# The DMA transpose of a counted block, issued in seven pieces between evacuations on ScalarE

## The chip, the cores and the metric

One Trainium2 chip, one core of it. The metric is device time in microseconds (us) from launch to end; lower is better. Durations below come from one profiled execution, totals from runs.

## The reference

A graph of 6,250 nodes with 64 features and 200,000 edges (sorted by destination; destinations are drawn so that low node numbers have many more edges) goes through four layers, each with a residual and a layer norm:

```python
x = layernorm(x + L0(x, edge features, src, dst))      # attention: softmax over a node's in-edges
x = layernorm(x + L1(edge_index, x))                   # 3 hops, acc of D^-1/2 A D^-1/2 powers
x = layernorm(x + L2(x, edge_index))                   # 1 hop, norm = deg^-1/2[row] * deg^-1/2[col]
x = layernorm(x + L3(x, edge_index))                   # x Wr + b + mean over edges, both directions
```

L0 needs two matrix products for each edge and a gather of the source's projection. The other layers need sums over edges, of the kind segment_sum(x[col], row); the kernel does them as products with a dense matrix of counts (how many edges lead from node a to node b), which it builds once. The last layer needs the counts in both orientations.

## The kernel before

Nodes lie in 49 blocks of 128 (6,272 with padding). The run has three parts: set-up, the edge loop, and the rest (softmax sums, then the hops, which are matmuls with the stored counts).

The edge loop has 50 iterations of four groups (`edge_group`). A group is 8 tiles of 125 edges: SP loads their features (250 KB, L344, and 500 KB, L345) and stores 254 KB of messages (L353); GpSimd gathers eight tiles of projections (L446); TensorE multiplies (L1247, L1248); VectorE combines (L656 to L664).

Into the same loop the building of the counts is threaded. For each half group, VectorE makes one-hot matrices of eight "meetings" (`mark`, L672), and TensorE multiplies them (`meet`, L1267) into windows of 4 nodes by all nodes, two windows (a pair) to a PSUM bank, four banks in turn. TensorE runs its instructions in order, so a match that waits for a free bank holds up the edge matmuls behind it.

ScalarE empties the banks (`catch`). A block of 128 nodes is 16 pairs, steps j = 0 to 15. At each step it waits until a pair is complete, copies the bank into `caught` as f16, 16 minus the count (L1033), does the work of `after` for the block before, waits for its copy, and clears the bank (L1038), which lets TensorE go on. Two `caught` buffers alternate. At the end of the block it issues the store of `caught` to `turning` in DRAM (L1042), and at the head of the next block it loads the sixteen numbers of matches to wait for into its registers.

`after(j, b, ...)` deals with the block before, between the evacuations:

- j = 0 to 6: cap a seventh of `caught` to fp8 (L1065); j = 7: store the result (L1070)
- j = 4 (`TURN_AT`): wait for the store to `turning` (`caught_out`), then issue the DMA transpose of all 6,272 rows of `turning` into `turned` (L1052)
- j = 9 to 15 (`CAP_AT` on): cap a seventh of `turned` (L1077), at j = 9 behind a wait for the transpose; j = 15: store it (L1081)

After the loop the same seven-part work is done for the last block without evacuations, then ScalarE computes an exponential (L1104) for which VectorE waits. A second counting with f16 counts (`raw`) is there for inputs with counts over 16; it isn't run here.

ScalarE's DMAs (L1042, L1052, L1070, L1081) are issued from its own instruction queue, in order with its activations; the engine can still be working on activations already handed to it.

Of the kernel before, what the change touches and what calls it, by code (L numbers as in the profile page):

```python
# [27 lines left out]
PADDED = BLOCKS * LANES  # L28
# [25 lines left out]
HOPS = 5  # L54
MSGW = DIM + 1
GRP = 7
SLOTS8, SLOTS16 = 6, 3
SPLIT = LANES // 8 * 7
ROW_PARTS = (slice(0, SPLIT), slice(SPLIT, ROWS))
# [3 lines left out]
def gnn_kernel(nc, x, x_t, src, dst, ends, edge_k, edge_q, w_in, w_q, w_out, gamma, beta, w_last, b_last, out):  # L63
# [6 lines left out]
    turning = nc.dram_tensor("counts_to_turn", [PADDED, LANES], F16, kind="Internal").ap()  # L70

    counts = nc.dram_tensor("counts", [BLOCKS, LANES, 2, PADDED], F16, kind="Internal").ap()
    counts8 = nc.dram_tensor("capped_counts", [GRP, GRP, LANES, GRP, BGW // 2], F16, kind="Internal").ap()
    counts8_t = nc.dram_tensor("capped_counts_turned", [BLOCKS, LANES, PADDED // 2], F16, kind="Internal").ap()
# [3 lines left out]
    with ctx:  # L78
        def sem(name):
            return ctx.enter_context(nc.semaphore(name))  # L80
# [136 lines left out]
        xs_next = sb("xs_next", [LANES, BLOCKS, 2 * DIM + 1], F16)  # L217
        ztg = sb("ztg", [LANES, GRP * LANES], F32)
        cnt_d = sb("cnt_d", [LANES, BLOCKS], F32)
# [38 lines left out]
            sem("nt_ready"), sem("nt_t"), sem("nt_copied"), sem("nt_mm"), sem("nt_out"))  # L258
        class Count:
            def __init__(self, name):  # L260
                self.marked, self.met, self.free, self.caught_out, self.turned_in, self.t_ready, self.t_out, self.c_ready, self.c_out, self.begun, self.caught = (
                    sem(f"{name}_{what}") for what in ("marked", "met", "free", "caught_out", "turned_in", "t_ready", "t_out", "c_ready", "c_out", "begun", "caught"))
        count, recount = Count("count"), Count("recount")
        built = sem("built")
        lot_in = [sem(f"lot_in{u}") for u in range(SLOTS8)]
# [10 lines left out]
        assert OCTS * OCT >= EDGE_TILES + WINDOWS - 1 and OCTS * OCT <= LISTS * LANES  # L276
        CAP = 16.0
        WIDE = 2 * DIM + 1
        PIECES = 7
        PIECE = PADDED // PIECES  # L280
        CAP_AT, TURN_AT = 9, 4
        xs = (xs_first, xs_next)
        LOTS = GRP * GRP

        def of_group(t, g):
            return t[:, GRP * g:GRP * (g + 1)]

# [15 lines left out]
        def parts_of(stage, width):  # L303

            bank = 3 * (stage % 2)
            if width == WIDE:
                return [(ps[:, bank + q, 0:w * WIDE].rearrange("p (j c) -> p j c", c=WIDE), lambda t, q=q, w=w: t[:, 3 * q:3 * q + w])
                        for q, w in enumerate((3, 3, 1))]
            return [(ps[:, bank:bank + 2, :].rearrange("p k (b c) -> p (k b) c", c=LANES)[:, 0:GRP, :], lambda t: t)]

# [9 lines left out]
        def _(sp):  # L320
# [64 lines left out]
            def load_lot(n):  # L385
                hop, g, lot = n // LOTS, n // GRP % GRP, n % GRP
                if n >= SLOTS8:
                    sp.wait_ge(lot_used, n - SLOTS8 + 1)
                lots = counts8[g, lot, :, :, :].rearrange("p k c -> p (k c)") if hop < HOPS else counts8_t[n - HOPS * LOTS, :, :]
                sp.dma_start(slots8[n % SLOTS8], lots).then_inc(lot_in[n % SLOTS8], 16)  # L390
# [617 lines left out]
        def _(sc):  # L1008
# [12 lines left out]
            def catch(b, s, to, views, raw, first=False):  # L1021

                caught, turned, _, _, capped_t, capped_c = views
                before = caught[:, 1 - s, :, :].rearrange("p h c -> p (h c)")
                _, needs = nc.values_load_multi_w_load_instructions(
                    bass.at_runtime_partition(done_need[0:1, :], b // (LANES // BLOCK_PAIRS))[:, bass.ds((b % (LANES // BLOCK_PAIRS)) * BLOCK_PAIRS, BLOCK_PAIRS)],
                    engines=[mybir.EngineType.Activation], min_val=CREDIT + 1, max_val=OCTS * OCT + CREDIT)
                for j in range(BLOCK_PAIRS):
                    bank = j % BANKS
                    held = ps[:, bank, 0:PAIR]  # L1030
                    nodes = slice(j * 2 * WIN, (j + 1) * 2 * WIN)
                    sc.wait_ge(to.met, needs[j])
                    sc.activation(caught[:, s, :, nodes], held.rearrange("p (n h) -> p h n", h=BLOCKS), ACT.Copy if raw else ACT.Relu,  # L1033
                                  **({} if raw else dict(bias=sixteen[:, 0:1], scale=-1.0))).then_inc(to.caught, 1)
                    if not first:
                        after(j, b - 1, before, to, views, raw)
                    sc.wait_ge(to.caught, b * BLOCK_PAIRS + j + 1)
                    sc.activation(held, held, ACT.Copy, scale=0.0).then_inc(to.free, 1)  # L1038
                sc.wait_ge(to.free, (b + 1) * BLOCK_PAIRS + BANKS)
                if raw:  # L1040
                    sc.dma_start(counts[bass.ds(b, 1), :, 1, :].rearrange("a p c -> (a p) c"), caught[:, s, :, :].rearrange("p h c -> p (h c)")).then_inc(to.t_out, 16)
                sc.dma_start(turning.rearrange("(h l) c -> l h c", l=LANES), caught[:, s, :, :]).then_inc(to.caught_out, 16)  # L1042

            def after(j, b, caught, to, views, raw):

                _, turned, _, _, capped_t, capped_c = views
                if j == TURN_AT:
                    sc.wait_ge(to.caught_out, (b + 1) * 16)
                    if raw:
                        sc.wait_ge(to.c_out, (b + 1) * 16)  # L1050
                    sc.nop().then_inc(to.begun, 1)
                    sc.dma_start(turned, turning, transpose=True).then_inc(to.turned_in, 16)  # L1052
                if raw and j == CAP_AT:
                    sc.wait_ge(to.turned_in, (b + 1) * 16)
                    sc.dma_start(counts[bass.ds(b, 1), :, 0, :].rearrange("a p c -> (a p) c"), turned).then_inc(to.c_out, 16)
                if raw and j == BLOCK_PAIRS - 1:
                    sc.wait_ge(to.t_out, (b + 1) * 16)
                if raw:
                    return
                if j < PIECES:  # L1060
                    if j == 0:
                        sc.wait_ge(to.t_out, (b + 1) * 16)
                        sc.nop().then_inc(to.begun, 1)
                    cols = slice(j * PIECE, (j + 1) * PIECE)
                    ins = sc.activation(capped_t[:, cols], caught[:, cols], ACT.Relu, bias=sixteen[:, 0:1], scale=-1.0, saturate=False)  # L1065
                    if j == PIECES - 1:
                        ins.then_inc(to.t_ready, 1)
                if j == PIECES:
                    sc.wait_ge(to.t_ready, b + 1)
                    sc.dma_start(counts8_t[bass.ds(b, 1), :, :].rearrange("a p c -> (a p) c"), capped_t.bitcast(F16)).then_inc(to.t_out, 16)  # L1070
                if j >= CAP_AT:
                    if j == CAP_AT:
                        sc.wait_ge(to.turned_in, (b + 1) * 16)
                        sc.wait_ge(to.c_out, (b + 1) * 16)
                        sc.nop().then_inc(to.begun, 1)
                    cols = slice((j - CAP_AT) * PIECE, (j - CAP_AT + 1) * PIECE)
                    ins = sc.activation(capped_c[:, cols], turned[:, cols], ACT.Relu, bias=sixteen[:, 0:1], scale=-1.0, saturate=False)  # L1077
                    if j == BLOCK_PAIRS - 1:
                        ins.then_inc(to.c_ready, 1)
                        sc.wait_ge(to.c_ready, b + 1)  # L1080
                        sc.dma_start(counts8[:, bass.ds(b // GRP, 1), :, bass.ds(b % GRP, 1), :].rearrange("g a p k c -> (a p) g (k c)"),  # L1081
                                     capped_c.bitcast(F16).rearrange("p (g c) -> p g c", g=GRP)).then_inc(to.c_out, 16)

            def catch_all(to, views, raw):
                sc.nop().then_inc(to.c_out, 16)
                if not raw:
                    sc.nop().then_inc(to.t_out, 16)
                catch(0, 0, to, views, raw, first=True)
                with sc.Fori(0, BLOCKS // 2) as i:
                    for k in range(2):  # L1090
                        catch(2 * i + 1 + k, 1 - k, to, views, raw)
                last = views[0][:, 0, :, :].rearrange("p h c -> p (h c)")
                for j in range(BLOCK_PAIRS):
                    after(j, BLOCKS - 1, last, to, views, raw)
                sc.wait_ge(to.c_out, 16 * (BLOCKS + 1))
                if not raw:
                    sc.wait_ge(to.t_out, 16 * (BLOCKS + 1))
                sc.nop().then_inc(built, 1)
# [42 lines left out]
            k = 2  # L1141
# [39 lines left out]
            begun = k  # L1181
# [6 lines left out]
            k = begun  # L1188
# [231 lines left out]
```

## Time and profile before

| | us |
|---|---|
| median of 3 runs (4921.45, 4923.23, 4960.19) | 4923.23 |
| the profiled execution's own time | 4937.84 |
| its span, first to last instruction | 4936.0 |
| the edge loop with matches, from the first L1267 to the last | 283 to 3257 |
| TensorE busy in the span | 3590.1 (73%) |
| GpSimd busy | 2367.8 (48%) |
| VectorE busy | 2225.8 (45%) |
| ScalarE busy | 1434.2 (29%) |

Busy shares are means over parts with different limits; the loop takes 60% of the span and is read by itself. PE, DVE, ACT, POOL and SP are TensorE, VectorE, ScalarE, GpSimd and SyncE. "ACTq" rows are what ScalarE's queue issues, and their duration is the time for which the queue is held. Brackets give the idle time ahead of a row and what ended it; "issue" is idle in which the engine waited for nothing that the profile shows.

### The profile page before, as it was taken

Reading aid. Unit: us, or ns where it says so; the run is one execution under the profiler, and the core shown is the slowest. Engines: PE = TensorE matmul, PEld = TensorE weight load, DVE = VectorE, ACT = ScalarE, POOL = GpSimd, SP = SyncE. Lnnn points to the kernel's source line nnn. Section 1 sums busy time; section 2 is a strip of 40 time slices with the busy share of each in tenths; the row PEclk is TensorE's granted clock in tenths of the full one; section 3 lists DMA queues with packets and bytes.
Section 4 is the critical chain, followed back from the end, with each engine's and each line's share of the span. In section 5 each row is a group of like instructions: output and inputs, shape, how many; then the busy total and the mean of one; then the engine's idle time right before and its main releaser. Section 6 shows DMA issues by size and latency. Waiting matters only on the chain. (4 is left out here: it accounts for less than half of the span.)

```text
span 4936.0 us, 75751 instructions
## 1 busy us (share of the span) xinstructions
PE 3590.1 (73%) x24417; PEld 2866.2 (58%) x24418; DVE 2225.8 (45%) x4426; ACT 1434.2 (29%) x2398; POOL 2367.8 (48%) x2029
## 2 busy tenths in 40 slices
PE   2299899899899888888887886830000039999998
PEld 2177667677666666666655664620000029999998
DVE  7345344444444444434343433359997062133204
ACT  0001233344455554555555554530000000000000
POOL 4788777777777666667666665610000700000000
PEclk9755555555555555555555555555555559999999
DMA  4144787987888877887877778766775218788885
GB/s 120 44 116 122 130 172 177 174 189 193 180 193 208 183 192 179 201 186 200 196 171 192 192 193 159 191 173 179 213 216 164 24 40 289 262 292 293 292 285 190
DMA packets 959184, 908.34 MB, mean 184 GB/s; under 512 B 745526, under 2 KB 832598, under 8 KB 953970
## 3 DMA queue, kind: packets, MB, share of 16 engines
q1 hardware_dynamic: 151339, 504.40, 33.0%
q10 hardware_dynamic: 672222, 288.90, 27.4%
q0 software_dynamic: 135472, 112.82, 10.9%
q8 instruction: 121, 1.98, 0.2%
q14 instruction: 30, 0.24, 0.0%
HBM read 558.46 MB, written 267.02 MB: 167 GB/s over the span
## 5 line engine op out<-in xcount | busy, mean ns | idle before, releaser
L446 POOL DMA_INDIRECT rows_mem<-node_projections,gidx x1600 | 2049.6, 1281 | 485.2 <-issue 479.5
L1247 PE MATMUL ps<-w_edge,feats 64*125 64x128 f32 x3200 | 1258.2, 495 | 76.2 <-DVE rows_mem L659 73.3
L1248 PE MATMUL ps<-wq,feats 128*125 128x64 f32 x3200 | 1088.2, 442 | 0.0
L1248 PEld LDWEIGHTS ps<-wq,feats 128*125 128x125 f32 x3200 | 788.8, 308 | 361.8 <-issue 361.7
L1247 PEld LDWEIGHTS ps<-w_edge,feats 64*125 64x125 f32 x3200 | 784.7, 304 | 339.2 <-issue 168.7
L656 DVE TENSOR_TENSOR rows_mem<-ps,rows_mem 125x256 f32<-125x256 f32 x400 | 169.9, 425 | 1669.4 <-PE ps L1248 1475.6
L1267 PE MATMUL ps<-count_mem 128*128 128x196 f16 x3136 | 606.1, 366 | 335.1 <-ACT ps L1038 311.6
L1033 ACT ACTIVATE count_mem<-ps,sixteen 128x392 f16<-128x392 f32 x784 | 452.1, 577 | 1299.9 <-PE ps L1267 958.1
L1267 PEld LDWEIGHTS ps<-count_mem 128*128 128x128 f16 x3136 | 457.4, 150 | 414.5 <-issue 376.5
L1065 ACT ACTIVATE count_mem<-count_mem,sixteen 128x896 fp8e4<-128x896 f16 x343 | 354.3, 1034 | 457.4 <-issue 456.7
L1324 PE MATMUL ps<-mem_a,ring 128*128 128x128 f16 (+1 forms) x7203 | 411.2, 220 | 67.0 <-DVE mem_a L872 67.0
L1324 PEld LDWEIGHTS ps<-mem_a,ring 128*128 128x128 fp8e4 x7203 | 410.8, 98 | 67.2 <-issue 67.2
L672 DVE TENSOR_TENSOR count_mem<-turned_lists,key_no 128x1568 f16<-128x1568 f16 x392 | 379.3, 968 | 49.4 <-PE ps L1267 49.2
L1038 ACT ACTIVATE ps<-ps 128x392 f32<-128x392 f32 x784 | 381.0, 486 | 45.0 <-ACT count_mem L1077 41.4
L1286 PE MATMUL ps<-ident,seg 125*65 125x125 f32 x1 | 0.5, 472 | 510.8 <-DVEq L765 510.8
L1077 ACT ACTIVATE count_mem<-count_mem,sixteen 128x896 fp8e4<-128x896 f16 x343 | 353.9, 1033 | 26.1 <-DMA count_mem<-counts_to_turn 25.4
L745 DVE TENSOR_TENSOR_SCAN seg<-keep_on,seg 125x80 f32<-125x80 f32 x1300 | 356.5, 358 | 0.1
L477 POOL DMA_INDIRECT agg<-running_sums,last_i x49 | 48.8, 996 | 602.3 <-DMA running_sums<-seg 587.7
L1286 PEld LDWEIGHTS ps<-ident,seg 125*65 125x65 f32 x1 | 0.2, 183 | 510.9 <-DVEq L765 510.9
L897 DVE SCALAR_TENSOR_TENSOR node_mem<-ps,node_mem 128x192 f32<-128x192 f32 (+2 forms) x70 | 29.9, 434 | 566.8 <-ACT node_mem L1138 566.8
L1324 PE MATMUL ps<-xs_next,ring 128*128 128x128 f16 x4802 | 273.5, 220 | 5.1 <-issue 5.1
L1324 PEld LDWEIGHTS ps<-xs_next,ring 128*128 128x128 fp8e4 x4802 | 273.2, 98 | 5.2 <-issue 5.2
(223 smaller groups left out, 2241.2 us busy)
## 6 DMA issues: line engine op xcount, KB each, us to landing
ring<-capped_counts SPq DMA_DIRECT2D x245, 784.0 KB, 4.5
feats<-in_edge_q SPq DMA_DIRECT2D x200, 500.0 KB, 5.4
counts_to_turn<-count_mem ACTq DMA_DIRECT2D x49, 1568.0 KB, 14.7
feats<-in_edge_k SPq DMA_DIRECT2D x200, 250.0 KB
messages<-msg_mem SPq DMA_DIRECT2D x200, 227.5 KB
seg<-messages SPq DMA_DIRECT2D x20, 2275.0 KB
running_sums<-seg ACTq DMA_DIRECT2D x20, 2275.0 KB
capped_counts_turned<-count_mem ACTq DMA_DIRECT2D x49, 784.0 KB
```

The source lines that it names most:

```text
L446: gp.indirect_dma_start(gat[:, u, j, :], None, table, bass.IndirectOffsetOnAxis(ap=gidx[:, u, j:j + 1], axis=0), bounds_check=last_node, o ...
L656: v.tensor_tensor(kv, pv[:, :, :, DIM:2 * DIM], gv[:, :, :, DIM:2 * DIM], ALU.add).then_inc(edge_step, 1)
L672: ins = v.tensor_tensor(one_hot[:, s, :, :, :], values[:, bass.ds(o * OCT, OCT)].rearrange("p (q k) -> p q k", k=2).unsqueeze(2).to_broadc ...
L745: ins = v.tensor_tensor_scan(seg[:, u, :, c], keep_on[:, bass.ds(g * RUN, RUN)], seg[:, u, :, c], 0.0 if first else seg[:, (u - 1) % RING, ...
L1033: sc.activation(caught[:, s, :, nodes], held.rearrange("p (n h) -> p h n", h=BLOCKS), ACT.Copy if raw else ACT.Relu, **({} if raw else dic ...
L1038: sc.activation(held, held, ACT.Copy, scale=0.0).then_inc(to.free, 1)
L1065: ins = sc.activation(capped_t[:, cols], caught[:, cols], ACT.Relu, bias=sixteen[:, 0:1], scale=-1.0, saturate=False)
L1077: ins = sc.activation(capped_c[:, cols], turned[:, cols], ACT.Relu, bias=sixteen[:, 0:1], scale=-1.0, saturate=False)
L1247: pe.matmul(o[:, 0:2 * DIM], kf[h * DIM:(h + 1) * DIM, u, c * ROWS:(c + 1) * ROWS], w_edge[h * DIM:(h + 1) * DIM, :], start=True, stop=True)
L1248: m = pe.matmul(o[:, 2 * DIM:3 * DIM], qf[:, u, t * ROWS:(t + 1) * ROWS], wq[:, :], start=True, stop=True)
L1267: pe.matmul(windows[:, bass.ds(places[q], KEYS)], in_lane[:, s, q // 2, :, q % 2], in_key[:, s, q // 2, :, q % 2], start=False, stop=False ...
L1324: m = pe.matmul(tile_of(stage, s, width), slot[:, j, s * LANES:(s + 1) * LANES], xs[k % 2][:, b0 + j, 0:width], start=(lot == 0 and j == 0 ...
```

## The change

The one transpose of 6,272 rows at j = 4 becomes seven of 896 rows, one at each of the steps 4 to 10. Each has a semaphore of its own, and the capping of a seventh at step j >= 9 waits for that seventh alone. A bump of `begun` that was made once at j = 9 is now made at each of the steps 9 to 15.

```diff
+PIECES = 7
+PIECE = PADDED // PIECES
...
-                self.marked, self.met, self.free, self.caught_out, self.turned_in, self.t_ready, ...
+                self.turned_in = [sem(f"{name}_turned_in{k}") for k in range(PIECES)]
...
                     sc.nop().then_inc(to.begun, 1)
-                    sc.dma_start(turned, turning, transpose=True).then_inc(to.turned_in, 16)
-                if raw and j == CAP_AT:
-                    sc.wait_ge(to.turned_in, (b + 1) * 16)
+                if TURN_AT <= j < TURN_AT + PIECES:
+                    rows = slice((j - TURN_AT) * PIECE, (j - TURN_AT + 1) * PIECE)
+                    sc.dma_start(turned[:, rows], turning[rows, :], transpose=True).then_inc(to.turned_in[j - TURN_AT], 16)
+                if raw and j == TURN_AT + PIECES:
+                    for k in range(PIECES):
+                        sc.wait_ge(to.turned_in[k], (b + 1) * 16)
...
                 if j >= CAP_AT:
+                    sc.wait_ge(to.turned_in[j - CAP_AT], (b + 1) * 16)
                     if j == CAP_AT:
-                        sc.wait_ge(to.turned_in, (b + 1) * 16)
                         sc.wait_ge(to.c_out, (b + 1) * 16)
-                        sc.nop().then_inc(to.begun, 1)
+                    sc.nop().then_inc(to.begun, 1)
                     cols = slice((j - CAP_AT) * PIECE, (j - CAP_AT + 1) * PIECE)
                     ins = sc.activation(capped_c[:, cols], turned[:, cols], ACT.Relu, bias=sixteen[:, 0:1], scale=-1.0, saturate=False)
```

## Rows read from the trace of the kernel before

**Rows 1.** The page: TensorE's busy time, its 40 slices, and the granted clock

```profile
PE 3590.1 (73%) x24417; PEld 2866.2 (58%) x24418; DVE 2225.8 (45%) x4426; ACT 1434.2 (29%) x2398; POOL 2367.8 (48%) x2029
...
PE   2299899899899888888887886830000039999998
...
PEclk9755555555555555555555555555555559999999
```

**Rows 2.** Busy time by stretch, at the loop's start and near its end

```profile
283.00:1200.00 917.00, 863.00 (x3119) 641.96 (x3119) 423.82 (x781) 273.30 (x448) 713.99 (x601) 0.50 0.70 158
...
2800.00:3200.00 400.00, 311.93 (x1119) 227.42 (x1118) 153.49 (x282) 213.25 (x352) 248.51 (x210) 0.50 0.82 186
```

**Rows 3.** Who waited for whom, whole span: us in total, times, longest

```profile
ACT count_mem L1033 <- PE ps L1267: 958.1, 211, 249.2
...
ACT count_mem L1065 <- issue: 456.7, 49, 25.8
...
ACT count_mem L1033 <- issue: 341.9, 41, 9.1
...
PE ps L1267 <- ACT ps L1038: 311.6, 113, 18.4
...
ACT count_mem L1077 <- DMA count_mem<-counts_to_turn: 25.4, 10, 5.5
```

**Rows 4.** Timeline of ScalarE in one block: start us, us, engine, line

```profile
2432.51 0.39 ACTq L1042 DMA_DIRECT2D counts_to_turn<-count_mem  x1
...
2447.17 1.04 ACT L1065 ACTIVATE count_mem<-count_mem,sixteen 128x896 fp8e4<-128x896 f16 x1
2447.82 7.35 ACTq L1052 DMA_TRANSPOSE count_mem<-counts_to_turn  x1
...
2448.52 0.58 ACT L1033 ACTIVATE count_mem<-ps,sixteen 128x392 f16<-128x392 f32 x1
2455.22 1.04 ACT L1065 ACTIVATE count_mem<-count_mem,sixteen 128x896 fp8e4<-128x896 f16 x1 [6.12 <-issue]
...
2457.05 1.03 ACT L1065 ACTIVATE count_mem<-count_mem,sixteen 128x896 fp8e4<-128x896 f16 x1
...
2460.21 0.57 ACT L1033 ACTIVATE count_mem<-ps,sixteen 128x392 f16<-128x392 f32 x1
2460.81 0.48 ACT L1038 ACTIVATE ps<-ps 128x392 f32<-128x392 f32 x1
...
2463.76 0.59 ACT L1033 ACTIVATE count_mem<-ps,sixteen 128x392 f16<-128x392 f32 x1 [1.47 <-PE ps L1267]
...
2481.86 0.39 ACTq L1042 DMA_DIRECT2D counts_to_turn<-count_mem  x1
```

**Rows 5.** DMAs on the tile counts_to_turn: duration of issue, ns min/median/max

```profile
L1042 ACTq DMA_DIRECT2D counts_to_turn<-count_mem x49: 393/394/466, 490.9 to 3259.5; - x49
L1052 ACTq DMA_TRANSPOSE count_mem<-counts_to_turn x49: 5816/8321/26268, 530.4 to 3270.0; - x49
```

**Rows 6.** DMA rate, 3268 to 3280 us, in slices of 0.3 us

```profile
GB/s 218 218 218 217 126 0 0 0 0 0 29 186 172 265 291 272 280 281 290 290 290 290 290 290 290 290 290 290 290 290 122 0 0 0 0 0 0 0 209 418
```

**Rows 7.** TensorE's waits for L1038 at a transpose: first and last of 34

```profile
671.34 1.49 PE L1267 MATMUL ps<-count_mem 128*128 128x196 f16 x8 [6.99 <-ACT ps L1038]
...
3236.35 0.83 PE L1267 MATMUL ps<-count_mem 128*128 128x196 f16 x4 [1.22 <-ACT ps L1038]
```

**Rows 8.** Timeline of VectorE behind the loop

```profile
3291.48 0.99 DVE L726 TENSOR_SCALAR keep_on<-mem_c 125x1600 f32<-125x1600 f32 x1 [7.51 <-ACT mem_a L1104]
```

**Rows 9.** Timeline of GpSimd over parts of three groups

```profile
2867.23 0.48 POOL L444 COPY gidx<-src_mem 125x8 int32 x1 [4.55 <-DVE rows_mem L659]
...
2879.00 1.26 POOL L446 DMA_INDIRECT rows_mem<-node_projections,gidx  x1 [0.30 <-issue]
...
2884.56 0.47 POOL L444 COPY gidx<-src_mem 125x8 int32 x1 [4.30 <-DVE rows_mem L659]
...
2897.78 0.48 POOL L444 COPY gidx<-src_mem 125x8 int32 x1 [0.18 <-DVE rows_mem L659]
```

More of the change, by code:

```diff
@@ L260, in __init__ @@
             def __init__(self, name):
-                self.marked, self.met, self.free, self.caught_out, self.turned_in, self.t_ready, self.t_out, self.c_ready, self.c_out, self.begun, self.caught = (
-                    sem(f"{name}_{what}") for what in ("marked", "met", "free", "caught_out", "turned_in", "t_ready", "t_out", "c_ready", "c_out", "begun", "caught"))
+                self.turned_in = [sem(f"{name}_turned_in{k}") for k in range(PIECES)]
+                self.marked, self.met, self.free, self.caught_out, self.t_ready, self.t_out, self.c_ready, self.c_out, self.begun, self.caught = (
+                    sem(f"{name}_{what}") for what in ("marked", "met", "free", "caught_out", "t_ready", "t_out", "c_ready", "c_out", "begun", "caught"))
         count, recount = Count("count"), Count("recount")
@@ L278, in gnn_kernel @@
         WIDE = 2 * DIM + 1
-        PIECES = 7
-        PIECE = PADDED // PIECES
         CAP_AT, TURN_AT = 9, 4
```

## The prediction

> **What bounds the kernel now.** I read the page first: TensorE is at work for 3590 us of the 4936, and from the third to the twenty-seventh slice it is 80 to 90% busy at a granted clock of 0.5, the 1.2 GHz level [rows 1]. That stretch is the edge loop, 283 to 3257 us. After it come a chain on VectorE and the hops, which the change doesn't touch, so the question is only how long the loop lasts. By stretch [rows 2], TensorE is busy 863 of 917 us at the start of the loop but 312 of 400 near its end, while ScalarE goes from 273 of 917 to 213 of 400. No engine fills up, yet something takes TensorE's time as the blocks get cheaper for it.
>
> The waits say what [rows 3]: TensorE waited 311.6 us, 113 times, for L1038, the clearing of a bank by ScalarE. ScalarE in turn waited 958.1 us for TensorE's matches, but it also stood 456.7 us ahead of L1065 and 341.9 us ahead of L1033 with nothing to wait for but its own queue ("issue"). The reader is to see two engines that hold each other up: four banks go round, ScalarE copies and clears each, and when its queue stands still for longer than TensorE takes to fill the free banks, TensorE stops, and with it the edge matmuls queued behind the waiting match.
>
> One block shows where [rows 4]. From one L1042 (2432.51) to the next (2481.86) is 49.4 us. At its head some 8.3 us pass (341.9 by 41, rows 3): a DMA is issued and the sixteen bounds are loaded. Then the transpose holds the queue from 2447.82 for 7.35 us, and the next activation, L1065, comes after 6.12 us of idle: what had been handed to the engine before (up to the L1033 of 2448.52) hides 1.2 us. ScalarE waits for TensorE three times in that block, 5.6 us (the first 1.47); TensorE stalls 7.0 us in it.
>
> How long is an issue of the transpose, and why? 5.8 us at least, 8.3 in the median, 26.3 at most [rows 5], and 10.1 in the mean of its 49 rows. In the last block nothing else moves; the issue takes 5.82 us and the data flow at 290 GB/s [rows 6], where 1,605,632 bytes take 5.5 us and end about 1 us behind the issue. So even the fastest issue lasts as long as its data, and in the long ones SP's loads of features share the DMA engines. The issue is held to the pace of the transfer; what the instruction itself costs lies under that and isn't visible.
>
> Now the size of the prize. I sorted the 113 rows of the timeline in which TensorE waits for L1038 by what ScalarE was doing [rows 7]: 34 waits (the first 6.99 us, the last 1.22) overlap an issue of the transpose or the 2.5 us behind it, together 177 us; 32 belong to the head of a block, 84 us; 47 others, most of 0.87 us, are the catching up behind one of the two, 50 us, of which about 17 follow a transpose.
>
> **The change part by part.** First the budget of a block, over the 48 periods between L1042s (2768.6 us). Without ScalarE's waits for TensorE in them (565.5), its idle at the transpose (444.9) and its wait at L1077 (25.4), 1732.8 us, 36.1 a block, are its own work and the head. With the transpose and that wait it needs 45.9. TensorE, its stalls taken out, needs 40 to 47 us a block from the 25th on and more before. So in the late blocks ScalarE needs as much as TensorE, and its longest halts exceed what four banks buffer.
>
> Removed: one issue of median 8.3 us, whose idle is 9.3 us a block (444.9 by 48).
>
> Added: seven issues, at steps 4 to 10. A piece has 224 KB, 0.8 us of data at 290 GB/s. Its issue is bounded below by the plain DMA of the same queue, 0.39 us, and above, if it didn't shrink at all, by 5.8 [rows 5]. The part that follows the pace of the data should shrink with them, so I take 0.39 + 5.82/7 = 1.2 us. What of it shows on ScalarE? In the block above the transpose began 0.65 us behind the start of an L1065 [rows 4], with 1.2 us of cover left; where no capping (1.03 us) precedes, some 0.5 us of cover are left. Steps 8 and 9 are such, as steps 7 and 8 cap nothing: 2 x (1.2 - 0.5) + 5 x 0 = 1.4 us of idle a block. The six added bumps of a semaphore and six added waits are some 0.5 us a block by my estimate: twelve at 0.04, the L1038 of 2460.81 following 0.03 us behind the end of the L1033 it waits for.
>
> Waits: step 9 now waits for piece 0, step 15 for piece 6, each five steps behind its issue. A step with capping is 1.8 us (L1065 at 2455.22 and 2457.05), so 9 us for 0.8 us of data. Queued behind such a wait are the capping, the clearing of the bank and so TensorE; with SP's bursts in between I allow 1 us a block. The wait for the block's store (`caught_out`) stays where it is; L1070 is now issued between pieces and may wait behind one, as it did behind the whole.
>
> ScalarE's need becomes 36.1 + 1.4 + 0.5 + 1 = 39 us, below TensorE's 40 to 47, and outside the head it is nowhere still for over 1 us. The 177 + 17 us of stalls go. Not all stay gone: in the last 20 blocks the margin is only 1 to 4 us, and ScalarE will sometimes be behind when a head comes; I give back 1 us for each, 20 us. The head's 84 us and the rest stay. In the last block the transpose stands on the path: VectorE waits 7.51 us for the exponential, which ScalarE reaches only behind its stores [rows 8]; with L1065 and two cappings under the pieces I take 3 us off (between 5 off and 3 added).
>
> Sum: -177 - 17 + 20 - 3 = -177 us. The profiled execution took 4937.84 us (span 4936.0) and would take 4761. It lies 14.6 us above the median of the runs, which becomes 4923.2 - 177 = **4746 us**.
>
> A rule against the change: the trace shows the whole transpose at 290 GB/s [rows 6], and the Trainium skill (DMA: Bandwidth & Descriptors, Rules for kernel authors) asks for 1 MiB and more in a DMA for full bandwidth; the whole is above that, a piece below. The same page's section on the anatomy of one DMA gives about 2 us fixed for each; seven not overlapped would by that estimate put 12 us on the last landing.
>
> **The rivals.** *The pieces are blocked as the whole was* (17 in 100). The queue holds only part of a transpose ahead of its data, as the issue ends about 1 us before them. Spread over 12 us, the pieces meet one of SP's bursts in nearly every block. If the blocked time stays, 10.1 us and seven times 0.39 make 12.8, of which 5 x 1.2 + 2 x 0.5 = 7 are hidden: 5.8 us of idle where 9.3 were, and 62% of the stalls stay. Gain 0.38 x 194 = 74 us: 4849. For it speaks the spread from 5.8 to 26.3 us; against it, that a seventh of the data at a time should find room.
>
> *GpSimd takes over* (7 in 100). From the copy at 2867.23 to the end of the eighth gather at 2880.26 are 13.03 us [rows 9]; TensorE's group without a stall is 13.22 us (2884.56 to 2897.78, where GpSimd waited only 0.18). Gathers 5% slower in a denser loop would cost 196 x (0.65 - 0.19) = 90 us: 4836. Against it: over the whole loop GpSimd still waits for TensorE's pace.
>
> *Slower* (9 in 100): an issue of a transpose is mainly a price per instruction. At c us a piece the idle is 5(c - 1.2) + 2(c - 0.5), and ScalarE needs 36.6 + 7c - 7; that is today's 45.9 at c = 2.3. Slower by over 1% takes 2 us more in each of some 25 late blocks, c = 2.6. At c = 5.8 the need is 70 us; the 42 blocks that are shorter now, 53.6 us on average, grow by 16.5, and the time is 4923 + 690 = 5613. Against it speaks only that the fastest issue equals the time of its data.
>
> *It changes nothing* (7 in 100): spread out, the transfer lasts longer, each landing comes late, and the idle moves from L1065 to L1077, at the same length. 4920.
>
> **How the numbers follow.** My forecast has 60 in 100, with 4700 to 4800 as its own range: the lower end if a piece costs 0.4 us and stalls at the head shrink with it, the upper if 70 us are given back. Within 1%, 49 us, is about what a measurement of this kernel can't tell from no change. Faster than that are the forecast and nine tenths of the first two rivals: 0.81. Within it the last rival and the rest of those two, 0.10; slower 0.09. The range of 8 in 10 leaves out the last two rivals and 4 in 100 of tails: 4690 to 4880.
>
> **What would show it.** Right: some 343 issues of 1.0 to 1.4 us in place of 49 of 8; the idle ahead of L1065 from 457 us to below 100; TensorE's waits for L1038 from 312 us to some 130, most of them at heads; the loop's end near 3083. Wrong: pieces of 2 us and over, or a spread of them up to many; hundreds of us of waits for the transpose's DMA ahead of L1077; VectorE waiting for gathers in mid-loop; head stalls that grow well past 84 us.

## The result, and the profile after

| | before, us | after, us |
|---|---|---|
| median | 4925.49 (4 runs, 4921.45 to 4960.19) | 4737.86 (4 runs, 4730.09 to 4747.45) |
| profiled execution (span) | 4937.84 (4936.0) | 4730.09 (4728.3) |
| first to last match in the loop | 283.2 to 3256.8 | 283.3 to 3052.1 |

The ratio is 0.96, with a 95% interval of 0.9563 to 0.9637: 188 us off the median, where 177 were forecast. Of the 207.7 us between the two spans, 204.7 lie inside the loop. The rest of the program is as long as it was, to within 3 us.

The page of the kernel after, its busy times, the slices of TensorE and the granted clock, beside [rows 1]:

```profile
PE 3579.2 (76%) x24417; PEld 2871.5 (61%) x24418; DVE 2223.4 (47%) x4426; ACT 1449.7 (31%) x2398; POOL 2386.7 (50%) x2029
...
PE   2199999989999999999988889700000249999998
...
PEclk9755555555555555555555555555555569999999
```

TensorE does the same work in less time; its nines now reach to the end of the loop. Who waited for whom (us in total, times, longest), beside [rows 3]:

```profile
ACT count_mem L1034 <- PE ps L1271: 943.9, 248, 249.5
...
DVE rows_mem L657 <- DMA rows_mem<-node_projections,gidx: 376.2, 59, 21.3
...
ACT count_mem L1034 <- issue: 350.0, 42, 9.5
...
POOL gidx L445 <- DVE rows_mem L660: 165.3, 125, 7.3
...
PE ps L1271 <- ACT ps L1039: 124.5, 58, 6.9
ACT count_mem L1081 <- issue: 102.2, 83, 6.1
ACT ps L1039 <- issue: 98.4, 67, 2.5
...
ACT count_mem L1069 <- issue: 53.3, 73, 7.2
```

L1034, L1039, L1069 and L1081 are the L1033, L1038, L1065 and L1077 of before. TensorE's waits for the clearing of a bank fall from 311.6 us to 124.5. Sorted as in the prediction, the share of the transpose falls from 177 us to 2.3 (2 waits), that of the head rises from 84 to 98 (37 waits) and the catching up falls from 50 to 24. ScalarE's idle at the issues falls from 456.7 us ahead of one line to 102.2 + 98.4 + 53.3 = 253.9 us ahead of three, three quarters of it in bits of under 2 us. The issues themselves, beside [rows 5]; the piece takes 1.17 us at least, 1.19 in the median, 6.55 at most, and the first of the two answers' columns of times is ns:

```profile
L1055 ACTq DMA_TRANSPOSE count_mem<-counts_to_turn x343: 1165/1194/6550, 530.2 to 3074.7; - x172
L1043 ACTq DMA_DIRECT2D counts_to_turn<-count_mem x49: 393/393/463, 491.0 to 3054.8; - x49
```

One block on ScalarE's timeline, beside [rows 4]:

```profile
2307.78 0.39 ACTq L1043 DMA_DIRECT2D counts_to_turn<-count_mem  x1
2316.65 0.59 ACT L1034 ACTIVATE count_mem<-ps,sixteen 128x392 f16<-128x392 f32 x1 [8.89 <-issue]
...
2322.57 1.04 ACT L1069 ACTIVATE count_mem<-count_mem,sixteen 128x896 fp8e4<-128x896 f16 x1
2322.79 1.20 ACTq L1055 DMA_TRANSPOSE count_mem<-counts_to_turn  x1
2323.50 0.49 ACT L1039 ACTIVATE ps<-ps 128x392 f32<-128x392 f32 x1
...
2328.82 0.59 ACT L1034 ACTIVATE count_mem<-ps,sixteen 128x392 f16<-128x392 f32 x1 [1.19 <-PE ps L1271]
2328.82 1.17 ACTq L1055 DMA_TRANSPOSE count_mem<-counts_to_turn  x1
2330.04 1.04 ACT L1069 ACTIVATE count_mem<-count_mem,sixteen 128x896 fp8e4<-128x896 f16 x1 [0.63 <-issue]
...
...
2331.53 0.45 ACTq L1074 DMA_DIRECT2D capped_counts_turned<-count_mem  x1
...
2332.14 2.09 ACTq L1055 DMA_TRANSPOSE count_mem<-counts_to_turn  x1
2332.49 0.58 ACT L1034 ACTIVATE count_mem<-ps,sixteen 128x392 f16<-128x392 f32 x1
2334.34 0.48 ACT L1039 ACTIVATE ps<-ps 128x392 f32<-128x392 f32 x1 [1.26 <-issue]
```

The first piece costs nothing: the engine still has its L1069 to do. The piece of 2328.82 is issued when ScalarE has just waited for TensorE (1.19 us), so nothing is in hand to cover it, and 0.63 us show; but ScalarE is then ahead of TensorE, and no bank is late. The piece of 2332.14 shows 1.26 us; it stands at a step without capping, right behind ScalarE's own store of the capped block (L1074). In this block TensorE waits for a clearing only at the head, behind the 8.89 us: 3.18 and 0.87 us. The halts at the pieces are short enough for the four banks.

### The profile page after: what moved, and what is told of

It is laid out like the page before. It is cut to its first block and busy times, and to the rows that moved or that the text cites. A ratio compares the mean times of both kernels' runs of the same rounds, so it can differ in the third digit from the quotient of the medians.

```text
span 4728.3 us, 76339 instructions
## 1 busy us (share of the span) xinstructions
PE 3579.2 (76%) x24417; PEld 2871.5 (61%) x24418; DVE 2223.4 (47%) x4426; ACT 1449.7 (31%) x2398; POOL 2386.7 (50%) x2029
## 5 line engine op out<-in xcount | busy, mean ns | idle before, releaser
L447 POOL DMA_INDIRECT rows_mem<-node_projections,gidx x1600 | 2075.9, 1297 | 480.1 <-issue 467.5
L1034 ACT ACTIVATE count_mem<-ps,sixteen 128x392 f16<-128x392 f32 x784 | 452.5, 577 | 1293.9 <-PE ps L1271 943.9
L1271 PE MATMUL ps<-count_mem 128*128 128x196 f16 x3136 | 600.2, 367 | 143.3 <-ACT ps L1039 124.5
L1271 PEld LDWEIGHTS ps<-count_mem 128*128 128x128 f16 x3136 | 468.8, 154 | 205.8 <-issue 167.5
L1039 ACT ACTIVATE ps<-ps 128x392 f32<-128x392 f32 x784 | 380.0, 485 | 152.1 <-issue 98.4
L1081 ACT ACTIVATE count_mem<-count_mem,sixteen 128x896 fp8e4<-128x896 f16 x343 | 354.4, 1035 | 108.7 <-issue 102.2
L1069 ACT ACTIVATE count_mem<-count_mem,sixteen 128x896 fp8e4<-128x896 f16 x343 | 355.2, 1037 | 54.3 <-issue 53.3
```

Source lines behind the costliest of these rows:

```text
L447: gp.indirect_dma_start(gat[:, u, j, :], None, table, bass.IndirectOffsetOnAxis(ap=gidx[:, u, j:j + 1], axis=0), bounds_check=last_node, o ...
L1271: pe.matmul(windows[:, bass.ds(places[q], KEYS)], in_lane[:, s, q // 2, :, q % 2], in_key[:, s, q // 2, :, q % 2], start=False, stop=False ...
```

## The experiments

All are edits of the kernel after or before. Their times are medians, in us, with the ratio to runs of the kernel before on the same chip.

### Seven pieces, all at step 4

```diff
-                if TURN_AT <= j < TURN_AT + PIECES:
-                    rows = slice((j - TURN_AT) * PIECE, (j - TURN_AT + 1) * PIECE)
-                    sc.dma_start(turned[:, rows], turning[rows, :], transpose=True).then_inc(to.turned_in[j - TURN_AT], 16)
+                if j == TURN_AT:
+                    for k in range(PIECES):
+                        rows = slice(k * PIECE, (k + 1) * PIECE)
+                        sc.dma_start(turned[:, rows], turning[rows, :], transpose=True).then_inc(to.turned_in[k], 16)
```

> The seven pieces with their seven semaphores, but all issued at step 4, one behind the other. My theory (the gain comes from spacing: a piece finds room in the queue only when the one before has drained, and its issue hides behind activations): the seven issues together hold the queue for 8 us or more in each block, the idle ahead of the next L1065 is 7 us and more a block, TensorE's waits for ScalarE's clearing come back to 250 to 350 us and the time to 4880 to 4960 us. Rival (the gain comes from the finer semaphores, or from smaller transfers as such): 4740 to 4800 us.

Measured: 5022, ratio 1.0205 (1.0155 to 1.0254). That is some 2% slower than before. One block of it, and its waits:

```profile
2487.16 1.20 ACTq L1056 DMA_TRANSPOSE count_mem<-counts_to_turn  x1
2488.38 8.25 ACTq L1056 DMA_TRANSPOSE count_mem<-counts_to_turn  x6
2496.68 1.04 ACT L1070 ACTIVATE count_mem<-count_mem,sixteen 128x896 fp8e4<-128x896 f16 x1 [8.02 <-issue]
```

```profile
ACT count_mem L1070 <- issue: 549.4, 49, 20.9
...
PE ps L1272 <- ACT ps L1039: 402.6, 119, 15.6
```

Seven pieces, their semaphores and their sizes are all there, and the gain is not: TensorE waits 402.6 us. The spacing is what gains. My ranges of the time and of the waits (250 to 350 us) were both too low: I had expected the kernel before back. But from the first issue to the end of the seventh it takes 9.3 us at least and 11.4 in the median, where the whole transpose took 5.8 and 8.3. A piece right behind another takes 1.31 us at least, the first of them 1.19.

### Four pieces of 1568 rows, fourteen of 448

```diff
+TURNS = 4
+TURN = PADDED // TURNS
...
+                if TURN_AT <= j < TURN_AT + 2 * TURNS and (j - TURN_AT) % 2 == 0:
+                    k = (j - TURN_AT) // 2
+                    rows = slice(k * TURN, (k + 1) * TURN)
+                    sc.dma_start(turned[:, rows], turning[rows, :], transpose=True).then_inc(to.turned_in[k], 16)
...
-                    sc.wait_ge(to.turned_in[j - CAP_AT], (b + 1) * 16)
+                    for k in range(-(-(j - CAP_AT) * PIECE // TURN), -(-(j - CAP_AT + 1) * PIECE // TURN)):
+                        sc.wait_ge(to.turned_in[k], (b + 1) * 16)
```

With fourteen, `TURNS = 14` and two pieces are issued at each of the steps 4 to 10.

> Four pieces of 1568 rows at steps 4, 6, 8 and 10. If a piece costs a fixed part of about 0.4 us and the rest by its rows (theory), the least issue is 1.7 to 1.9 us; if the 1.17 us of a piece of 896 rows is mainly a price per instruction (rival), it stays at 1.2 to 1.3 us. The time: 4735 to 4770 us by the theory, with a little more idle at each piece but fewer pieces; the rival gives 4715 to 4740.

> Fourteen pieces of 448 rows, two at each of the steps 4 to 10. Theory (0.4 us fixed plus 0.77 us per 896 rows): the least issue is about 0.78 us, fourteen are 11 us a block in place of 8.3, idle grows by some 2 us a block in the late blocks and the time is 4745 to 4775 us. Rival (a price per instruction of 1.1 to 1.2 us): 16 us a block, ScalarE needs 6 to 8 us more in each block, and the time is 4800 to 4860 us.

Measured: four pieces 4738, ratio 0.9624 (0.9566 to 0.9682), like seven; fourteen 4786, ratio 0.9707 (0.9668 to 0.9747). Their issues, first of the four, then of the fourteen:

```profile
L1058 ACTq DMA_TRANSPOSE count_mem<-counts_to_turn x196: 1247/1690/8599, 531.4 to 3084.6; - x196
```

```profile
L1058 ACTq DMA_TRANSPOSE count_mem<-counts_to_turn x686: 1132/1287/5945, 530.5 to 3141.7; - x172
```

At the least 1.13 us for 448 rows, 1.17 for 896 and 1.25 for 1568: some 0.1 us for a thousand rows on top of 1.1 us for the instruction. The rival of both expectations is right about the least price, and mine (0.4 us and the rest by rows) falls. For the time of fourteen pieces both ranges missed: 4786 lies above mine (4745 to 4775) and below the rival's (4800 to 4860). The larger piece is held up more often: 68 of the 196 take over 2 us, where 60 of 343 do in the kernel after, and its median is 1.69 us. Carried on to 6,272 rows the slope would give 1.7 to 1.8 us, an extrapolation; the other 4 us of the 5.8 are then, by my estimate, the wait for the data. At fourteen pieces TensorE's waits are 186.0 us, 60 of them at issues, and ScalarE waits for TensorE only 698.1 us where the kernel after has 943.9: its slack is being used up.

### SP's loads made small, before and after

From the second iteration of the edge loop on, SP loads only the first 125 columns of each feature tile. The matmuls do the same work on columns loaded earlier, so this kernel leaves out most of the features. GpSimd's gathers and SP's stores stay.

```diff
+            half_row = TILES // 2 * ROWS
...
+                    w = half_row if first else ROWS
+                    w2 = 2 * w if first else ROWS
-                    sp.dma_start(kf[:, u, :], edge_k[bass.ds(g, 1), :, :] ...
-                    sp.dma_start(qf[:, u, :], edge_q[bass.ds(g, 1), :, :] ...
+                    sp.dma_start(kf[:, u, 0:w], edge_k[bass.ds(g, 1), :, 0:w] ...
+                    sp.dma_start(qf[:, u, 0:w2], edge_q[bass.ds(g, 1), :, 0:w2] ...
```

> The kernel before, but from the second iteration of the edge loop on SP loads only the first 125 columns of each feature tile, 125 KB a group in place of 750 KB; the matmuls then read old columns, so the numbers are left wrong and the work the same. Theory (the long issues of the transpose are those in which SP's loads share the DMA engines): all 49 issues lie between 5.8 and 9 us, none over 10; TensorE's waits for the clearing of banks fall from 312 us to between 170 and 230. Rival (the length of an issue has nothing to do with SP's loads): median 8.3 us, maximum over 20 us as before.

> The changed kernel with the same small loads. Theory: the 60 of 343 piece issues over 2 us vanish, nearly all take 1.17 to 1.3 us, the idle at the pieces falls from 241 us to about 130, and TensorE's waits fall from 124.5 us only by 10 to 30, as they are the head's. Rival (pieces over 2 us come from the transposes themselves, one waiting for the one before): some 60 stay.

Measured, one execution each: 4795 for the kernel before so edited, 4697 for the kernel after. Their issues and TensorE's waits, first of the edited kernel before, then of the edited kernel after:

```profile
L1056 ACTq DMA_TRANSPOSE count_mem<-counts_to_turn x49: 5774/7160/10675, 529.2 to 3131.1; - x49
...
PE ps L1271 <- ACT ps L1042: 200.8, 95, 6.9
```

```profile
L1059 ACTq DMA_TRANSPOSE count_mem<-counts_to_turn x343: 1165/1183/3147, 529.4 to 3041.3; - x172
...
PE ps L1275 <- ACT ps L1043: 114.6, 56, 7.0
```

The whole transpose's longest issue falls from 26.3 us to 10.7 (I had expected none over 10) and the least stays at 5.8. So the long issues are collisions with SP's loads; whether the two meet in the DMA engines or already in the issuing is not separated. The floor fits the pace of the data, 5.5 us. The collisions cost the kernel before 111 us of TensorE's waits (311.6 to 200.8), most of them at the transpose (177 to 71), and the kernel after 10. The change gains 98 us here where it gains 188 with full loads, and 86 us of TensorE's waits (200.8 to 114.6) where it takes off 187. So about half of its gain is that ScalarE no longer waits out a collision; this is an estimate, as each of these two kernels ran once and four executions of the kernel before lie up to 39 us apart.

Of the pieces over 2 us, 60 before the edit, 38 stay (none over 3.2). The idle at issues falls from 253.9 to 181.5 us, over the 48 periods from 241 to 169, where I had expected 130. I was wrong in laying all of them to SP. The trace shows where they are: 33 of the 38, and 31 of the 60, are the one piece of a block, at step 8, that is issued right behind ScalarE's own store of the capped block (784 KB). Its median issue is 2.14 us in the kernel after and 2.12 with small loads. That isn't the whole cause either: with the bounds loaded in four (next section) only 10 of 62 long pieces are that one, so it stays open what exactly holds a piece up there.

### The bounds of a block loaded four at a time

```diff
-                _, needs = nc.values_load_multi_w_load_instructions( ... BLOCK_PAIRS)], ...)
                 for j in range(BLOCK_PAIRS):
+                    if j % BANKS == 0:
+                        _, needs = nc.values_load_multi_w_load_instructions( ... + j, BANKS)], ...)
...
-                    sc.wait_ge(to.met, needs[j])
+                    sc.wait_ge(to.met, needs[j % BANKS])
```

> The changed kernel, with the sixteen bounds of a block loaded into registers four at a time, at steps 0, 4, 8 and 12, in place of all at the head of the block. Theory (what is left of TensorE's waits for ScalarE, 124.5 us, is nearly all the halt at the head, because it is longer than the banks buffer, not because ScalarE has too much to do): the waits fall below 50 us and the time to 4640 to 4690 us. Rival (a load has a fixed cost of some 2 us, so four add 4 to 6 us of work to each block and ScalarE's need becomes the bound of the late blocks): no gain or a loss, 4730 to 4800 us.

> The kernel before, with the bounds loaded four at a time as in the run before this one, and the transpose still whole. If a halt at the transpose and a halt at the head cost TensorE separately, its waits fall from 312 us by the 84 at the head and the time by 70 to 110 us, to 4815 to 4860. If the two halts are coupled (ScalarE enters the transpose already behind because of the head), the transpose's share shrinks too and the time falls below 4800.

Measured: on the kernel after 4675, ratio 0.9472 (0.9424 to 0.9521); on the kernel before 4978, ratio 1.0104 (1.0074 to 1.0134), that is 1% slower, by an interval that excludes no change. Who waited in the first:

```profile
ACT count_mem L1035 <- issue: 147.4, 118, 3.5
ACT count_mem L1070 <- issue: 140.1, 82, 7.1
...
PE ps L1272 <- ACT ps L1040: 45.8, 34, 4.1
```

and in the second:

```profile
ACT count_mem L1066 <- issue: 581.4, 49, 27.7
...
ACT count_mem L1034 <- issue: 127.8, 81, 3.4
...
PE ps L1268 <- ACT ps L1039: 303.5, 78, 15.0
```

The head was what the kernel after had left: its waits go from 124.5 to 45.8 us. On the kernel before the head's share of the waits falls from 84 to 5.5 us, but that of the transpose rises from 177 to 261, which neither of my two cases had. One block shows why that share rose:

```profile
2447.88 0.39 ACTq L1043 DMA_DIRECT2D counts_to_turn<-count_mem  x1
...
2462.97 6.97 ACTq L1053 DMA_TRANSPOSE count_mem<-counts_to_turn  x1
2469.98 1.04 ACT L1066 ACTIVATE count_mem<-count_mem,sixteen 128x896 fp8e4<-128x896 f16 x1 [9.52 <-issue]
```

The store to `turning` lands 14.9 us after its issue in the median. With the short head ScalarE comes to step 4 earlier, waits there for it, and goes from that wait straight into the 7 us of issue, 9.52 us of idle in one. So nothing was gained; why 1% was lost is shown only in part. In the profiled execution TensorE's waits for ScalarE are 8 us less than before, but its idle ahead of matches without a releaser is 38.6 us where it was 19.3, and this execution is the fastest of the four, 28 us under their median.

### Where the transpose starts, with the bounds in four

`CAP_AT, TURN_AT = 9, 4` becomes 9, 6 or 9, 5; the third run has four pieces at steps 6, 8, 10 and 12, the fourth the whole transpose at step 6.

> The changed kernel with the bounds loaded four at a time, and the seven pieces issued at steps 6 to 12 in place of 4 to 10. In the run with the bounds in four alone, the short head made ScalarE reach step 4 before the block's store had landed (34 waits, 106.6 us). Theory: two steps later the store has landed, those waits fall below 20 us, TensorE's waits from 45.7 to 15 to 30 us, and the time to 4635 to 4665 us. Rival (the cappings now come only three steps behind their piece, about 5 us, against a landing of 4.9 us in the median and 9.7 at most, so ScalarE waits at L1082 instead): 100 us and more of such waits, and the time 4670 to 4720.

> As the run before, but the pieces at steps 5 to 11. Theory: most of the waits for the store vanish, with four steps left between a piece and its capping: 4640 to 4670 us, within 15 us of the pieces at steps 6 to 12. Rival (the landing of pieces decides): this one is the faster by 20 us and more.

> Four pieces of 1568 rows at steps 6, 8, 10 and 12, bounds loaded four at a time. The price of an issue has turned out to be mainly fixed, 1.13 us for 448 rows, 1.17 for 896, 1.25 for 1568 at the least, so four pieces cost 5 us a block where seven cost 8. Theory: as ScalarE has no slack to spare only in the late blocks, this gives 0 to 20 us against seven pieces. Rival (the larger piece fills the queue's room and is blocked more often): 10 to 30 us slower than seven.

> The kernel before with the bounds in four and the whole transpose at step 6. The kernel before with the bounds in four at step 4 was 1% slower than before, as I read it because ScalarE then waited at step 4 for the store's landing (372 us in 31 waits) with the banks filling up, and went into the long issue behind. Theory: at step 6 that wait is gone, the idle ahead of the issue falls, and the time falls to 4830 to 4890 us, its transpose stalls (about 180 us) remaining. Rival (the whole transpose, starting later, lands after its cappings want it): waits at the first L1078 grow to over 150 us, and the time stays at 4920 to 4980.

| pieces, first step | us | ratio (95%) | TensorE's waits for ScalarE |
|---|---|---|---|
| 7, step 4 (the run above) | 4675 | 0.9472 (0.9424 to 0.9521) | 45.8 |
| 7, step 5 | 4663 | 0.9463 (0.9428 to 0.9498) | 48.0 |
| 7, step 6 | 4703 | 0.9516 (0.9489 to 0.9544) | 102.8 |
| 4, step 6 | 4727 | 0.9543 (0.9495 to 0.959) | 119.8 |
| whole, step 6 | 4875 | 0.9863 (0.9826 to 0.9899) | 244.3 |

ScalarE's waits for the transpose's data, of seven pieces from step 6, of seven from step 5 and of four from step 6:

```profile
ACT count_mem L1082 <- DMA count_mem<-counts_to_turn: 88.5, 53, 5.6
```

```profile
ACT count_mem L1082 <- DMA count_mem<-counts_to_turn: 36.4, 29, 6.2
```

```profile
ACT count_mem L1086 <- DMA count_mem<-counts_to_turn: 232.5, 77, 12.3
```

From step 6 the capping comes three steps behind its piece and waits for it; the rival was right there in kind, and so it was about step 5, which is 40 us faster (the two intervals just touch). Four larger pieces wait more still, 232.5 us, so fewer issues gain nothing when a piece must also land soon; the 24 us that they take longer lie within the intervals. For the whole transpose the wait for the store does go (from 581.4 to 481.8 us ahead of L1066), and the time falls into the range of my theory, though its cappings wait 163.3 us for the data as the rival had it. Seven pieces from step 5 with the bounds in four are the fastest kernel of the study, 5.4% under before, but their interval overlaps that of step 4.

## Why the prediction was right, and which of its steps were not

**The bound.** Right. TensorE's waits for ScalarE were forecast to fall from 311.6 to some 130 us, and are 124.5. That the transpose's share of 177 us would go is right (2.3 left), and the run with all pieces at step 4, which keeps the count and loses the spacing, has 402.6.

**The price of a piece.** The mechanism was wrong and the number right by luck. The sum of 1.2 us is what was measured (1.17 to 1.19), and the way to it is wrong. I took 0.39 us for the instruction and 0.83 for the data; it is 1.1 for the instruction and hardly anything for the rows. A seventh of the time of the data happens to add up to the same; for fourteen pieces the working gave 0.78, and 1.13 came. The "slower" rival named the right mechanism at the wrong size: a price per instruction it is, but of 1.1 us, under its break-even of 2.3.

**The idle that shows.** Forecast 1.4 us a block; over the 48 periods it is 241.2 us, 5.0 a block. Two things failed: the cover of 1.2 us is not there when ScalarE has just waited for TensorE (the 0.63 us of 2330.04), and 60 of 343 pieces take over 2 us, half of them right behind ScalarE's own store. With the added semaphore work (36.1 to 36.8 us, where 0.5 was forecast) and next to nothing for landings (6.3 us in all, where 48 were allowed), ScalarE's need is 41.9 us a block, not 39. It cost little: the share of the transpose in TensorE's waits is 2.3 us, as these halts are short and, in the block shown, come while ScalarE is ahead.

**What is given back.** I gave back 20 us in the late blocks. The head's waits rose by 14 us, and the catching up fell by 26, where 17 were forecast. Together the stalls fell by 187.1 us, where 174 were forecast.

**Outside the stalls.** The loop lost 17.6 us more than its stalls. Of these 10.4 are TensorE's own busy time in the loop (2613.8 to 2603.4 us for the same matmuls, whose ends are modelled), 4.7 idle of the matches without a releaser (19.3 to 14.6) and 1.5 waits of the edge matmuls for VectorE (22.9 to 21.4); 1 us is left. No step of the forecast covered them, and in part they are scatter: the two profiled executions lie 20 us further apart than the two medians. In the last block, where I took 3 us off, nothing is gained: from the last match to VectorE's L726 it was 34.7 us [rows 8], and it is 35.1:

```profile
3052.11 0.83 PE L1271 MATMUL ps<-count_mem 128*128 128x196 f16 x4 [0.42 <-ACT ps L1039]
...
3087.22 0.99 DVE L727 TENSOR_SCALAR keep_on<-mem_c 125x1600 f32<-125x1600 f32 x1 [7.94 <-ACT mem_a L1108]
```

With no evacuations in between, the pieces stand close behind one another there: 10.6 us from the first issue to the end of the last, where the whole took 5.8.

**The rivals.** The first one kept 62% of the stalls, some 120 us, and 2.3 are left. But its idle, 5.8 us a block, is nearer to the measured 5.0 than my 1.4; it fails in taking the stalls to shrink only in step with the idle. Of my signs of being wrong one came in part: VectorE waits for gathers 376.2 us where it was 193.3, though not in mid-loop but in its first 700 us (311.5 where it was 158.7). GpSimd's own waits fell from 382.7 to 165.3 us. So that reserve is being eaten, without yet costing: the edge matmuls' waits for VectorE didn't grow. The DMA share over 1200 to 2000 us is now 0.94, by this row (us, busy us of PE, PEld, DVE, ACT and POOL, clock, DMA share, GB/s), where it was 0.84:

```profile
1200.00:2000.00 800.00, 767.72 (x2766) 567.54 (x2764) 374.68 (x691) 447.07 (x727) 611.72 (x520) 0.50 0.94 207
```

**The rule on size.** Pieces of 224 KB in place of 1.5 MB lost nothing that shows: ScalarE waited 6.3 us for them in all, against 25.4 before. The Trainium skill's advice of 1 MiB and more (DMA: Bandwidth & Descriptors, Rules for kernel authors) is about bandwidth, and here the latency was under other work. Where it was not, the piece from step 6 against the piece from step 5, it cost 40 us. The estimate of 12 us on the last landing went by a figure that the page's section on the anatomy gives for DMAs issued by GpSimd, and these are ScalarE's; a piece here lands 4.9 us after its issue in the median, and that was hidden. The same page (Issuing engines are not separate DMA queues) calls the issue time usually small against the DMA itself; the whole transpose is an exception in this trace, 5.8 us of issue for 5.5 us of data.

## What to carry to other kernels

A DMA's issue can hold its engine's queue for as long as the data take, so look at the duration of the issue rows beside the plain DMA's, and ask what stands behind them in order. What counts first is whether any one halt is longer than what the buffers ahead of the waiting engine hold: with four banks 49 issues of 10.1 us cost 177 us, and 343 of 1.5 us cost 2. Their sum counts once the issuing engine has no slack left: 686 of 1.4 us cost 60. Cut a long issue only together with spacing, and move neither its start ahead of the landing of its input nor its end close to its use. Whether the whole transpose would do no harm on the queue of another engine was not tried.

## What the runs showed of the hardware that I had not expected

- An issue of a DMA transpose has a price of its own of 1.1 us, about three times the 0.39 us of a plain DMA on the same queue, with 0.1 us per thousand rows of 256 bytes. Seven back to back take 9.3 us at least where one of the whole size takes 5.8.
- A transpose beside SP's loads and GpSimd's gathers moves data far more slowly than alone: one whole transpose was held for 22.85 us, in which all queues together moved 114 GB/s on average, where the lone one reached 290 [rows 6]. With the loads made small no issue took over 10.7 us.
- The recorded granted clock isn't always what the durations say. In three of the profiled executions (seven at once, fourteen pieces, seven from step 5) it is 0.997 over the whole span where the others have 0.5 through the loop, but the edge matmuls take the same 495 and 442 to 443 ns. First the kernel from step 5, then the kernel after:

```profile
L1252 PE MATMUL ps<-w_edge,feats 64*125 64x128 f32 x3200 | 1258.4, 495 | 64.9 <-DVE rows_mem L660 62.8 <-issue 1.2 <-DVEq L630 0.6
```

```profile
L1251 PE MATMUL ps<-w_edge,feats 64*125 64x128 f32 x3200 | 1258.4, 495 | 72.9 <-DVE rows_mem L660 71.1 <-issue 1.2 <-DVEq L630 0.6
```
